# Group-norm attention on one core: output projection in sixths around the tiles of maxima, half transpositions at steps 4 and 5, third tile of the next x normalised at steps 12 and 13

### What is the reference?

```python
x_norm = group_norm32(x, gamma, beta)                      # 32 groups, float32
qkv = jnp.einsum('oc,bchw->bohw', w_qkv, x_norm) + b_qkv[None, :, None, None]
q, k, v = jnp.split(qkv, 3, axis=1)                        # each to (b, 8, 64, 1024)
attn = jnp.einsum('bhdn,bhdm->bhnm', q, k) * d ** (-0.5)
attn = jax.nn.softmax(attn, axis=-1)
out = jnp.einsum('bhnm,bhdm->bhdn', attn, v).reshape(b, c, h, w)
proj = jnp.einsum('oc,bchw->bohw', w_proj, out) + b_proj[None, :, None, None]
return x + proj
```

### Which lines change?

Each group of the output projection is cut into six parts of two matmuls. The parts that stood at steps 9 and 13 ahead of both score tiles (four matmuls) are now two matmuls ahead of the first tile (Y_LEAD) and two between the first and the second (Y_PARTS); at the other steps the same four matmuls stand where they stood. The wait for the transposed outputs of the image's last pair goes with part 4. For the last pair of an image, and for the last pair but one of all, outputs are transposed in halves; the transpositions of the first half are issued at steps 4 and 5 of the next pair and no longer at 0 and 1, except after the last pair. The second half of the third x tile of the next image is normalised at step 13 of pair 1 of an image and no longer at 14, and the load into its place follows it.

```diff
-        OT_AT, HALF_OT_AT = (7, 8), ((0, 1), (7, 8))
+        OT_AT, HALF_OT_AT = (7, 8), ((4, 5), (7, 8))
-        Y_LEAD = {9: ((0, 2),), 11: ((1, 0),), 13: ((1, 2),)}
-        Y_PARTS = {7: ((0, 0),), 8: ((0, 1),), 12: ((1, 1),)}
+        Y_LEAD = {9: ((0, 4),), 11: ((1, 0), (1, 1)), 13: ((1, 4),)}
+        Y_PARTS = {7: ((0, 0), (0, 1)), 8: ((0, 2), (0, 3)), 9: ((0, 5),), 12: ((1, 2), (1, 3)), 13: ((1, 5),)}
         Y_END = {10: 0, 14: 1}
-        XS_AT = (((0, 5), (0, 5)), ((1, 5), (1, 5)), ((1, 12), (1, 14)), ((2, 5), (2, 5)))
+        XS_AT = (((0, 5), (0, 5)), ((1, 5), (1, 5)), ((1, 12), (1, 13)), ((2, 5), (2, 5)))
+
+        def half_ot_at(g, half):
+            return HALF_OT_AT[half] if g < LAST or half else (0, 1)
                 for half in range(HALVES):
-                    if g > 0 and halved(g - 1) and t in HALF_OT_AT[half] and (g, half) != (ALL_PAIRS, 1):
-                        transpose_half(g - 1, HALF_OT_AT[half].index(t), half)
+                    if g > 0 and halved(g - 1) and t in half_ot_at(g, half) and (g, half) != (ALL_PAIRS, 1):
+                        transpose_half(g - 1, half_ot_at(g, half).index(t), half)
-            def project_out(b, i, part, bank, parts=3):
+            def project_out(b, i, part, bank, parts):
-                    elif part == 2:
+                    elif part == 4:
                         wait(pe, *placed(PAIRS * b - 1, half))
-                    project_out(b - 1, 2 * p + half, part, G[1])
+                    project_out(b - 1, 2 * p + half, part, G[1], parts=6)
```

### What did one profiled run look like?

How to read it: one execution, slowest core, us unless ns; L and a number is a source line. 1 busy time by engine, 2 the same in 40 slices (tenths; PEclk the granted TensorE clock), 3 DMA queues, 4 the chain that set the end, 5 groups by cost and what they waited for, 6 DMA issues and landing times.

```text
span 3402.1 us, 101092 instructions
## 1 busy us (share of the span) xinstructions
PE 3281.0 (96%) x40728; PEld 2034.6 (60%) x40728; DVE 2277.1 (67%) x4066; ACT 2751.1 (81%) x4094; POOL 2543.7 (75%) x2235
## 2 busy tenths in 40 slices
PE   2899999999999999999999999999999999999998
PEld 1455666666666666666665666666666665666665
DVE  7666766767667676766767767676766767666664
ACT  4688888888888888888888888788888888788786
POOL 5477777777777777777777777777777777777776
PEclk6999999999999999999999999999999999999999
DMA  3477887888888797887888888788788888777786
GB/s 105 92 148 135 159 158 152 158 157 159 146 163 158 146 168 147 158 156 154 162 150 163 148 161 161 146 165 151 154 161 152 161 152 162 148 146 148 136 152 130
DMA packets 1343506, 512.66 MB, mean 151 GB/s; under 512 B 1242432, under 2 KB 1291584, under 8 KB 1343040
## 3 DMA queue, kind: packets, MB, share of 16 engines
q1 hardware_dynamic: 1343040, 506.19, 78.6%
HBM read 69.74 MB, written 33.55 MB: 30 GB/s over the span
## 4 chain that ended last, share of the span: by engine, by line
PE 83%; DVE 6%; POOL 4%; ACT 2%; issue 2%; DMA 2%; SPq 1%; DVEq 0%; ACTq 0%; POOLq 0%
PE G L494 15%; PE F L573 12%; PE G L622 9%; PE G L524 8%; PE M L536 7%; PE O L579 6%; PE O L581 6%; PE O L580 6%; PE S L553 6%; PE S L554 6%; DVE mx L1062 2%; POOL flo L1412 2%; POOL plo L1405 2%; DMA qk<-mxs 1%; ACT fhi L869 1%
## 5 line engine op out<-in xcount | busy, mean ns | idle before, releaser
L1412 POOL TENSOR_TENSOR flo<-f,fhi 128x512 f16<-128x512 f32 x1024 | 1172.2, 1166 | 442.3 <-ACT f L871 412.9
L1405 POOL TENSOR_TENSOR plo<-p,phi 128x512 f16<-128x512 f32 x1024 | 1198.6, 1171 | 373.0 <-ACT p L860 370.4
L1052 DVE TENSOR_REDUCE fmx<-F 128x1 f32<-128x1024 f32 x512 | 626.8, 1224 | 559.5 <-PE F L573 559.5
L1062 DVE TENSOR_REDUCE mx<-M 128x1 f32<-128x512 f32 x1016 | 700.0, 689 | 434.3 <-PE M L536 433.0
L860 ACT ACTIVATE phi<-S 128x512 f16<-128x512 f32 x1024 | 623.7, 609 | 445.8 <-PE S L554 445.6
L494 PE MATMUL G<-xh,wT 128*128 128x512 f16 x3072 | 759.2, 380 | 6.5 <-DVE xh L1026 6.5
L860 ACT ACTIVATE p<-S 128x512 f32<-128x512 f32 x1024 | 625.4, 611 | 0.0
L869 ACT ACTIVATE fhi<-F,fbias 128x1024 f16<-128x1024 f32 x512 | 573.1, 1119 | 6.4 <-DVE fbias L1054 5.5
L871 ACT ACTIVATE f<-F,fbias 128x1024 f32<-128x1024 f32 x512 | 577.6, 1128 | 0.0
L573 PE MATMUL F<-qk 128*128 128x512 f16 x2048 | 526.0, 379 | 2.2 <-ACT f L871 2.2
L579 PE MATMUL O<-vb,phi 128*128 128x65 f16 x4096 | 476.9, 194 | 4.0 <-POOL plo L1405 3.0
(11 more groups left out here) (133 smaller groups left out, 5418.3 us busy)
## 6 DMA issues: line engine op xcount, KB each, us to landing
xin<-in_x_dram SPq DMA_DIRECT2D x64, 512.0 KB, 4.2
qk<-qkhi SPq DMA_DIRECT2D x256, 128.0 KB, 3.3
qk<-qkhi SPq DMA_DIRECT2D x512, 64.0 KB, 2.1
yb<-in_x_dram SPq DMA_DIRECT2D x60, 512.0 KB, 3.9
out_dram<-yb SPq DMA_DIRECT2D x60, 512.0 KB, 3.2
qk<-qklo SPq DMA_DIRECT2D x128, 128.0 KB, 3.2
qk<-qklo SPq DMA_DIRECT2D x256, 64.0 KB, 2.4
fhiT<-fhi SPq DMA_TRANSPOSE x512, 3.3
```

Source lines behind the costliest of these rows:

```text
L1052: nc.vector.tensor_reduce(fmx[:, n % 2:n % 2 + 1], F[:, :], AX.X, ALU.max, negate=True).then_inc(f_max, 1)
L1062: nc.vector.reduce_max(mx2[:, t, half:half + 1], bank[:, :], AX.X).then_inc(reduced, 1)
L1405: nc.gpsimd.tensor_tensor(plo[:, s % 2, :], p32[:, s % 2, :], phi[:, s % 2, :], ALU.subtract).then_inc(plo_done, 1)
L1412: lo = nc.gpsimd.tensor_tensor(flo[:, n % 2, cols], f32[:, cols], fhi[:, n % 2, cols], ALU.subtract)
```

### How long did it take before?

| | |
|---|---|
| median of 3 executions | 3403.39 us (3402.55 to 3405.98) |
| profiled execution | 3403.86 us, its span 3402.1 us |
| TensorE (PE) busy | 3281.0 us, 96% |
| ScalarE (ACT) busy | 2751.1 us, 81% |
| GpSimd (POOL) busy | 2543.7 us, 75% |
| VectorE (DVE) busy | 2277.1 us, 67% |
| granted clock of TensorE | 0.99 |

### Did it help?

Change in run time: -0.46%.

| | before | after |
|---|---|---|
| median | 3404.20 us (5 runs) | 3386.52 us (5 runs, 3384.46 to 3392.45) |
| ratio to before, 95% interval | | 0.9954 [0.9941, 0.9966] |
| span of the profiled execution | 3402.1 us | 3384.1 us |

The account below looks back on a forecast made before the run. The prediction took TensorE to bound the kernel, busy 96% of the span. It summed 22 us for the filled gaps plus 4 us for transpositions and normalising, less 3 us for ScalarE, to 23 us: 3381 us, range 3368 to 3396.

Parts of the forecast that it names:

- The gap between the two M tiles, step 9: Between the step's two M tiles: 0.28 us of TensorE time lost, which two moved projection matmuls (0.43 us) would remove.
- The number of pairs: Steps 9 and 13, in 60 of 64 pairs: 60 x 0.37 = 22 us gained, all on the chain.
- Step 13: Gap between the two M tiles at step 13, holding 0.21 + 0.86 us: about 0.09 us a pair goes.
- The half transpositions: DMA queue, moved behind the placing of the first queries: should delay nothing later, 2 us gained in all.
- The normalising: Moved to step 13 from step 14, which is crowded on VectorE: 2 us gained.
- ScalarE's scaling: Scaling of the projection on ScalarE waits for matmuls ending about 1 us later, near its limit around step 14: 3 us lost.

### Why was the prediction right on the time and wrong on where it came from?

**The main cause.** The kernel became 0.46% faster (3404.20 to 3386.52 us, ratio 0.9954) through two causes of like size and a smaller one, each measured alone. The output projection in sixths, which fills a gap of TensorE between the two tiles of maxima, gave 9.2 us (ratio 0.9973). The half transpositions at steps 4 and 5, which no longer stand on the DMA queue ahead of the queries that TensorE waited for, gave 7.5 us (0.9978). The second half of the third x tile normalised at step 13 instead of 14 gave 3.7 us (0.9989, interval up to 0.9999). Their sum, 20.4 us, each part with an uncertainty of about 3 us, lies just above the interval of the 15.7 us (11.6 to 20.1) measured for all three together and agrees with it within these uncertainties; three stalls at step 12, 2.9 us in the trace, come in the whole and in none of the parts.

**The time.** The forecast was 3381 us, 23 us less, in a range of 3368 to 3396 us. The time lies in the range and the sign was right, but the terms did not have these sizes.

**The gap between the two M tiles, step 9.** The prediction read from one pair that M tiles start 1.16 us apart while the work between fills 0.88 us, and that two projection matmuls would fill the 0.28 us. That mechanism is right: step 9 (its length, from the first matmul into S to that of the next step) went from 3.91 to 3.62 us in the first and the fourth pair of every image.

**The number of pairs: the step that failed.** It multiplied 0.37 us by 60 pairs to 22 us, "all of it on the chain". The sixths alone gave 9.2 us. The two matmuls do not come from nowhere: they had stood ahead of the first tile, where they covered its wait for the reduction of the step before. In an image's first pair that reduction starts early enough. In the second and third pair VectorE runs a subtraction of 0.72 us for the next image's x ahead of it, the reduction ends 0.33 us after TensorE is through with what is left ahead of the tile, and step 9 became 0.10 us longer (3.91 to 4.01 us). One timeline of a second pair, read on VectorE and not on TensorE alone, would have shown it: before, the reduction ended at 1829.41, only 0.10 us before the M tile that followed the four projection matmuls started (1829.51). The proof is the run in which that subtraction was moved from step 8 to step 9 in the changed kernel: step 9 fell to 3.62 us in all pairs, and the kernel took 3373.63 us instead of 3386.52 (in the profiled spans 10.1 us less), close to the 11 us that 28 such steps at 0.39 us make. The two times come from two sessions, in which the kernel before took 3405.45 and 3404.20 us. The Trainium skill, "Perfetto Trace Analysis", section "Tensor Engine Instruction (MATMUL, LD_WEIGHTS)", says that VectorE and ScalarE take their work strictly in order. The trace agrees: the reduction started 0.42 us after its tile in other steps, and 1.10 us after it here (tile at 1818.66, reduction at 1819.76), with the subtraction in between.

**Step 13.** 0.09 us a pair was forecast, and 0.09 us came (3.91 to 3.82 us) in three pairs of four; in the second pair the step grew by 0.12 us, and it did so with the sixths alone, so the move of the other half of the x tile to step 13 has no part in it. The half normalised at step 12 stands ahead of a reduction there in the same way; no run moved it.

**The half transpositions** were given 2 us and gave 7.5 us alone (interval 4.4 to 10.9 us): a term mis-sized. The prediction took the queue's time on them (2.35 + 1.28 us) and did not ask what at the other end waited for that queue. The waits said it: seven times, 6.7 us in all, an M tile stood waiting for queries placed by this queue. With the transpositions behind the placing of the queries all of these waits were gone, and step 7 of an image's first pair took 3.63 us each time.

**The normalising** was given 2 us, and alone gave 3.7 us, of an interval from 0.3 to 6.8 us. Step 15 of the second pair lost its wait for the cast of the maxima (0.31 us in each of 14 images), and 2.5 us more came from shorter waits for the placed maxima; at step 2, 0.24 us in each of 13 images, 3.0 us in all, was given back: ScalarE runs there without a pause, and TensorE waits for GpSimd's plo, which comes behind ScalarE's work.

**ScalarE's scaling** was to cost 3 us: it cost nothing that can be seen, as steps 10 and 14 kept their lengths within 0.2 us summed over all pairs. It does start later, but between it and the next exponentials there was room. After it at step 10 ScalarE still waits for TensorE (timeline of ScalarE, kernel after):

```profile
2584.63 0.75 ACT L842 ACTIVATE G<-G,bias,osc 128x512 f32<-128x512 f32 x1 [0.60 <-PE G L625]
2586.50 0.60 ACT L863 ACTIVATE phi<-S 128x512 f16<-128x512 f32 x1 [1.12 <-PE S L557]
```

So 13 us too much for the sixths and 3 us taken back for nothing stood against 5.5 and 1.7 us too little for the two others; these errors partly cancel and leave 2.6 us, and the three parts together gave, if anything, less than their sum. That the total came out only 5.5 us from the median is partly luck.

**What stays open** are the three stalls at step 12 (0.26, 1.02 and 1.61 us). In the largest, TensorE waits for GpSimd's plo, and GpSimd had stood before flo for a transposition of its last product (timeline of GpSimd, kernel after; then the half transpositions alone, same image):

```profile
2593.49 2.28 POOL L1415 TENSOR_TENSOR flo<-f,fhi 128x512 f16<-128x512 f32 x2 [4.67 <-DMA floT<-flo]
```

```profile
2598.32 2.27 POOL L1415 TENSOR_TENSOR flo<-f,fhi 128x512 f16<-128x512 f32 x2 [2.13 <-DMA floT<-flo]
```

Before the change this wait was 1.69 us, and with the sixths alone it was 3.08 us, in both without a stall of TensorE. So in this image the later transpositions lengthen it a little and the sixths more, and only with all three changes does it reach TensorE. No run took the changes two at a time, so this reading is argued and not shown. With the subtraction on VectorE moved as well there were five stalls at step 12 (0.33 to 0.99 us) and one of 1.68 us at step 11.

### What carries over to other kernels?

- A single buffer handed back and forth has a wait on both sides. Work moved from ahead of a pair of uses into the gap between them uncovers the wait ahead; read the consumer's queue just before the first use, in every variant of the step and not in one, before a saving is multiplied by a count.
- If a wait names a transfer, look at what was issued ahead of it on the same queue: two transpositions of 1.3 us that nobody needed for eight steps cost 7.5 us where they stood.
- Lay the two traces over each other by one instruction that occurs once a step. Lengths that agree to 0.01 us make each changed step visible, also where the recorded ends of matmuls hide a stall.

### What did the runs show that was not expected?

- An M tile that could have started 0.38 us earlier is shown with 0.21 us of idle time, and the gap of 0.28 us at step 9 before the change with 0.12 us between the recorded end of the 12 short matmuls and the second tile. The Trainium skill, "Perfetto Trace Analysis", section "Tensor Engine Instruction (MATMUL, LD_WEIGHTS)", calls TensorE's recorded end an estimate from a model; the trace agrees, as matmuls of 512 columns are recorded with 0.38 us and follow each other every 0.22 us.
- The turnaround of the bank, from one M tile to the next with nothing else in the way, is 1.16 us at step 9 and at step 13 before the change, of which the reduction is 0.69 us; the other 0.47 us is about 0.42 us from the tile's start to the reduction's and 0.05 us from the reduction's end to the next tile.
- Waits for a transfer repeat to 0.02 us from kernel to kernel when nothing ahead of them moves (the gains at step 7, 1.41, 1.22, 0.49, 0.43, 1.09, 1.95 and 1.19 us, are the same in the whole change and with the transpositions alone), and change by up to 2 us when something does (with the sixths alone one of 1.95 us was gone and one of 1.49 us came).
